# A new finishing stage between the attention and the scan, and loads and small products moved out of the scan's start

### What is the reference?

```python
x = _layernorm(x + _L0_gnn_ref(...))   # five rounds of a gated graph convolution
x = _layernorm(x + _L1_gnn_ref(...))   # graph convolutions on groups of nodes
x = _layernorm(x + _L2_gnn_ref(...))   # attention over the neighbours; ends with a normalisation and gelu
x = _layernorm(x + _L3_gnn_ref(...))   # the scan below

def step(h, i):                        # scan over the 128 nodes
    x = jnp.take(h_e, i, axis=1)
    x_par = jnp.einsum('bj,bjd->bd', row, h)          # row: node i of the normalised, transposed adjacency
    iou = x @ W_ioux.T + b_ioux + x_par @ W_iouh.T + b_iouh
    r, z = jnp.split(iou, 2, axis=1)
    r, z = (jax.nn.sigmoid(r), jax.nn.sigmoid(z))
    hc = jnp.tanh(x @ W_coux.T + b_coux + x_par * r @ W_couh.T + b_couh)
    h_new = z * x_par + (1.0 - z) * hc
```

### What was edited?

The near coefficients are loaded and multiplied during attention, the product on GpSimd. The finishing stage transposes X where it lies, with eight psum banks in place of four; two of each eight graphs are normalised on GpSimd, half of the layout copies go to VectorE, and each engine takes its parts in a staggered order. The scan's weights, biases, first inverse degrees, first two blocks of coefficients, first cut of the edges and the products of between are made in this stage. The scan's large buffers use the space of hn. Six of the first block's eight gate products stand behind the base sums.

```diff
 graph_attention (now also given near_adj, near_inverse, near_coefs)
+        @block.sync
+        def _(sp):
+            sp.wait_ge(near_cleared, 1)
+            for m in range(P // S):
+                part, width = slice(m * S, (m + 1) * S), min(REACH, P - m * S)
+                sp.dma_start(near_adj[part, :, 0:width], dram["adj_nm"][part, :, m * S:m * S + width]).then_inc(near_in, 16)
+                sp.dma_start(near_inverse[part, 0:width]..., dram["inverse_n"][m * S:m * S + width]...).then_inc(near_in, 16)
+            sp.wait_ge(near_ready, 1)
+            sp.dma_start(near_coefs, near_inverse[:]).then_inc(near_out, 16)
+            sp.wait_ge(near_out, 16)
...
+            nc.gpsimd.memset(near_adj[:], 0.0)
+            nc.gpsimd.memset(near_inverse[:], 0.0).then_inc(near_cleared, 1)
             for i in range(ITERATIONS):
                 in_turn(i, (0, bar), (4, invert), (2, widen))
+                if i == TILES:
+                    pool.wait_ge(near_in, 16 * 2 * (P // S))
+                    nc.gpsimd.tensor_tensor(near_inverse[:], near_inverse[:], near_adj[:].rearrange("p b q -> p q b"),
+                                            ALU.mult).then_inc(near_ready, 1)
 finish_attention
-            for it in range(0, ROUNDS):
-                for s in range(2):
...
-                    sp.dma_start(staged[:, s], X[:, part, :]).then_inc(staged_in[s], 16)
-                    sp.dma_start(x_kept[:, part, :], X[:, part, :]).then_inc(kept, 16)
+        PART = 8
+        PARTS_OF = B // PART
+        ON_POOL = 2
+        @block.sync
+        def _(sp):
+            for n in range(S):
+                sp.dma_start(ahead["inverse_group"][n * GB:(n + 1) * GB],
+                             inverse_t.rearrange("(b g) i -> b g i", g=NG)).then_inc(between_in, 16)
+            sp.dma_start(ahead["between"][:], dram["adj_between"]).then_inc(between_in, 16)
+            def keep_part(c):
+                sp.wait_ge(normed, c + 1)
+                sp.wait_ge(normed_pool, c + 1)
+                part = slice(c * PART, (c + 1) * PART)
+                sp.dma_start(x_kept[:, part, :], X[:, part, :]).then_inc(kept, 16)
+            load_inverse(sp, dram, ahead["inverse_fm"], 0, ahead["inverse_in"])
+            for name, source in (("wx", "L3_wx"), ("wh", "L3_wh"), ("bias_x", "L3_bx"), ("bias_h", "L3_bh"),
+                                 ("same_graph", "same_graph")):
+                sp.dma_start(ahead[name][:], dram[source]).then_inc(ahead["constants_in"], 16)
+            load_coefs(sp, near_coefs, ahead["coefs"], 0, ahead["coefs_in"])
+            load_coefs(sp, near_coefs, ahead["coefs"], 1, ahead["coefs_in"])
+            for c in range(PARTS_OF):
+                keep_part(c)
+            sp.wait_ge(ahead["constants_in"], 16 * 5)
 ScalarE
+            def bend(c):
+                part = hn[:, c * PART:(c + 1) * PART, :]
+                nc.scalar.activation(part, part, ACT.Gelu).then_inc(gelu_ready, 1)
+            def normalise(c):
+                act.wait_ge(shift_ready, c + 1)
+                for b in range(ON_POOL, PART):
+                    part = X[:, c * PART + b, :]
+                    one = nc.scalar.activation(part, part, ACT.Identity, bias=shift[:, c, b:b + 1], scale=rstd[:, c, b:b + 1])
+                one.then_inc(normed, 1)
+            def lay(c):
+                act.wait_ge(turned, 2 * c + 1)
+                nc.scalar.copy(x_fm[:, :, c * PART:c * PART + 4], ps[:, 2 * (c % 4), :]...).then_inc(laid_act, 1)
+            for i in range(ITERATIONS):
+                in_turn(i, (0, bend), (2, normalise), (3, lay))
 GpSimd
+            def scale(c):
...
+            def normalise(c):
+                pool.wait_ge(shift_ready, c + 1)
+                for b in range(ON_POOL):
+                    part = X[:, c * PART + b, :]
+                    one = nc.gpsimd.tensor_scalar(part, part, rstd[:, c, b:b + 1], shift[:, c, b:b + 1], ALU.mult, ALU.add)
+                one.then_inc(normed_pool, 1)
+            for i in range(ITERATIONS):
+                in_turn(i, (0, scale), (0, normalise))
+                if 2 <= i < 2 + S:
+                    cut_edges(nc, ahead["adj_span"], adj, keep, 0, i - 2, ahead["span_cut"])
+                if i == 5:
+                    pool.wait_ge(between_in, 16 * (S + 1))
+                if 5 <= i < 5 + SPAN // S - 1:
...
+                            nc.gpsimd.tensor_tensor(part, part, columns, ALU.mult).then_inc(ahead["between_ready"], 1)
 VectorE
+            def measure(c):
...
+                nc.vector.tensor_scalar(shift[:, c], mv[:, c, :, 0], -1.0, None, ALU.mult).then_inc(negated, 1)
+            def lay(c):
+                dve.wait_ge(turned, 2 * c + 2)
+                nc.vector.tensor_copy(x_fm[:, :, c * PART + 4:(c + 1) * PART], ps[:, 2 * (c % 4) + 1, :]...).then_inc(laid_dve, 1)
+            for i in range(ITERATIONS):
+                in_turn(i, (0, measure), (3, lay))
 TensorE
+            for c in range(PARTS_OF):
+                pe.wait_ge(normed, c + 1)
+                pe.wait_ge(normed_pool, c + 1)
...
+                        one = nc.tensor.transpose(ps[:, 2 * (c % 4) + k, b * P:(b + 1) * P], X[:, c * PART + 4 * k + b, :],
+                                                  consts["identity"][:])
 gated_scan (its first loads, waits, edge cuts and the six products of between are gone)
+            sp.wait_ge(kept, 16 * 8)
             load_kept(0)
...
-                for chunk in range(8):
+                for chunk in range(8) if span else (0, 4):
                     gates_of_x(span * BLOCKS, chunk, (R[0], Z[0]))
...
                 turn_base(NG - 1)
+                for chunk in () if span else (1, 5, 2, 6, 3, 7):
+                    gates_of_x(span * BLOCKS, chunk, (R[0], Z[0]))
```

More of the change, by code:

```diff
@@ L99, in store_joints, with load_coefs, load_inverse, cut_edges @@
                          X[node:node + k, graphs, :]).then_inc(stored, 16)
+def load_coefs(sp, near_coefs, coefs, block, landed):
+    for s in range(S):
+        rows = FIRST_OF[s + 1] - FIRST_OF[s]
+        sp.dma_start(coefs[:, block % 2, FIRST_OF[s]:FIRST_OF[s + 1]].rearrange("p q b -> p (q b)"),
+                     near_coefs[block * S + s, s + 1:REACH, :].rearrange("q b -> (q b)").unsqueeze(0)
+                     .broadcast_to([P, rows * B])).then_inc(landed[block % 2], 16)
+def load_inverse(sp, dram, inverse_fm, span, landed):
+    sp.dma_start(inverse_fm[:].rearrange("p i b -> p (i b)"),
+                 dram["inverse_n"][span * SPAN:(span + 1) * SPAN, :].rearrange("i b -> (i b)").unsqueeze(0)
+                 .broadcast_to([P, SPAN * B])).then_inc(landed, 16)
+def cut_edges(nc, adj_span, adj, keep, span, part, cut):
+    graphs, nodes = slice(part * S, (part + 1) * S), slice(span * SPAN, (span + 1) * SPAN)
+    nc.gpsimd.tensor_tensor(adj_span[:, graphs], adj[:, graphs, nodes],
+                            keep[:, nodes].unsqueeze(1).broadcast_to([P, S, SPAN]), ALU.mult).then_inc(cut, 1)
 def load_joints(sp, dram, x_in, pair, x_ready):
@@ L1114, in graph_attention @@
         block = ctx.enter_context(nc.Block())
+        @block.sync
[4 more added lines that the diff above has]
+                sp.dma_start(near_adj[part, :, 0:width], dram["adj_nm"][part, :, m * S:m * S + width]).then_inc(near_in, 16)
+                sp.dma_start(near_inverse[part, 0:width].rearrange("p q b -> p (q b)"),
+                             dram["inverse_n"][m * S:m * S + width].rearrange("q b -> (q b)").unsqueeze(0)
+                             .broadcast_to([S, width * B])).then_inc(near_in, 16)
+            sp.wait_ge(near_ready, 1)
+            sp.dma_start(near_coefs, near_inverse[:]).then_inc(near_out, 16)
+            sp.wait_ge(near_out, 16)
         @block.scalar
@@ L1282, in _, with finish_attention @@
                 in_turn(i, (1, score_pairs), (3, mix), (0, turn_x), (2, turn_att))
-def finish_attention(nc, dram, X, hn, x_fm, consts, x_kept, near_coefs):
+def finish_attention(nc, dram, X, adj, keep, hn, x_fm, consts, x_kept, kept, ahead, inverse_t, near_coefs):
     with ExitStack() as ctx:
@@ L1293, in sem @@
             return ctx.enter_context(nc.semaphore(name))
[L1295 to L1304, removed]
+        PART = 8
+        PARTS_OF = B // PART
+        ON_POOL = 2
+        stats = sb("stats3", [P, PARTS_OF, PART, 6])
+        mv = sb("mv3", [P, PARTS_OF, PART, 2])
+        rstd = sb("rstd3", [P, PARTS_OF, PART])
+        shift = sb("shift3", [P, PARTS_OF, PART])
+        ps = ctx.enter_context(nc.psum_tensor("ps3", [P, 8, 512], F32))
         gelu_ready = sem("gelu_ready")
@@ L1309, in finish_attention, with in_turn @@
         moments_ready = sem("moments3_ready")
-        var_eps = sem("var_eps3")
         rstd_ready = sem("rstd3_ready")
[L1312 to L1315, removed]
+        shift_ready = sem("shift3_ready")
+        negated, var_eps = sem("mean_negated"), sem("var_eps3")
+        normed, normed_pool = sem("normed3"), sem("normed3_pool")
         turned = sem("turned3")
```

(138 more changed lines are left out.)

54 lines of the change are left out of this document (15 added, 39 removed).

### Where does the old version spend its time?

One profiled execution on the slowest core, in us unless ns is written; L12 is line 12 of the kernel. 1 busy time (PEld: TensorE's weight loads), 2 busy tenths in 40 slices (PEclk: granted clock), 3 DMA queues, 4 the chain that ended last, 5 costly groups with the idle time before them and its releaser, 6 DMA issues. The chain is left out here.

```text
span 1251.8 us, 22143 instructions
## 1 busy us (share of the span) xinstructions
PE 996.1 (80%) x7285; PEld 668.0 (53%) x7285; DVE 859.2 (69%) x2850; ACT 490.2 (39%) x1142; POOL 541.0 (43%) x803
## 2 busy tenths in 40 slices
PE   8999999999999999959019951559868857966792
PEld 4666565656656656647017741436545645645561
DVE  3576877777777777754207989067777777777776
ACT  3444444444444444423007757523313322331331
POOL 2333444443435343410115645335736654573552
PEclk9999999999999999979559975665665666576655
DMA  4020201111111111000000005733543333544331
GB/s 156 1 72 10 66 22 45 34 35 52 35 47 37 45 43 25 11 20 1 16 24 1 1 1 151 260 106 98 119 130 80 93 78 118 118 108 131 65 72 45
DMA packets 74359, 80.43 MB, mean 64 GB/s; under 512 B 31108, under 2 KB 51332, under 8 KB 73732
## 3 DMA queue, kind: packets, MB, share of 16 engines
q1 hardware_dynamic: 72084, 78.06, 23.1%
q10 hardware_dynamic: 2160, 0.96, 0.3%
HBM read 59.22 MB, written 10.56 MB: 56 GB/s over the span
## 5 line engine op out<-in xcount | busy, mean ns | idle before, releaser
L400 POOL TENSOR_TENSOR zh<-z,h 128x512 f32<-128x512 f32 x64 | 96.8, 1513 | 218.3 <-ACT z L335 218.3
L1859 PE MATMUL ps<-x_near,wh 128*32 128x64 f32 x2048 | 76.9, 293 | 63.3 <-DVE x_near L1744 59.9
L539 DVE TENSOR_TENSOR n<-n,z 128x512 f32<-128x512 f32 x80 | 71.7, 896 | 51.2 <-ACT n L345 50.9
L529 DVE SCALAR_TENSOR_TENSOR n_pre<-ps,b_hh,r 128x512 f32<-128x512 f32 x80 | 59.6, 745 | 65.3 <-ACT r L333 65.3
L333 ACT ACTIVATE r<-ps,b_rz 128x512 f32<-128x512 f32 x80 | 55.0, 687 | 118.4 <-PE ps L675 118.4
L1859 PEld LDWEIGHTS ps<-x_near,wh 128*32 128x32 f32 x2048 | 48.6, 147 | 92.2 <-DVE x_near L1744 85.0
L1645 ACT ACTIVATE ps<-ps,bias 128x64 f32<-128x64 f32 x128 | 37.1, 290 | 152.5 <-PE ps L1859 152.3
L1708 POOL TENSOR_TENSOR sums<-sums,far 128x256 f32<-128x256 f32 (+7 forms) x116 | 88.0, 758 | 14.7 <-DVE sums L1802 14.7
L335 ACT ACTIVATE z<-ps,b_rz 128x512 f32<-128x512 f32 x80 | 55.0, 687 | 82.2 <-PE ps L679 82.2
L1692 POOL TENSOR_TENSOR x_near<-x_near,coefs 128x64 f32<-128x64 f32 x124 | 43.8, 353 | 95.1 <-DVE x_near L1744 54.6
L675 PE MATMUL ps<-agg_sb,w_both 128*128 128x512 f32 x160 | 83.0, 600 | 0.0
(11 more groups left out here) (219 smaller groups left out, 2426.1 us busy)
## 6 DMA issues: line engine op xcount, KB each, us to landing
coefs<-near_coefs SPq DMA_DIRECT2D x16, 320.0 KB, 6.9
coefs<-near_coefs SPq DMA_DIRECT2D x16, 288.0 KB, 7.1
h_in<-in_x_fm SPq DMA_DIRECT2D x16, 256.0 KB, 3.9
x_rows<-in_x_nm SPq DMA_DIRECT2D x16, 256.0 KB, 4.0
adj<-in_adj_nm SPq DMA_DIRECT2D x16, 256.0 KB, 3.1
X<-in_x_nm SPq DMA_DIRECT2D x8, 512.0 KB, 4.4
staged<-X SPq DMA_DIRECT2D x8, 512.0 KB, 3.2
x_kept_scratch<-X SPq DMA_DIRECT2D x8, 512.0 KB, 4.4
```

The source lines that it names most:

```text
L400: nc.gpsimd.tensor_tensor(zh[:, s, :], z[:, s, :], src[:, s, :], ALU.mult).then_inc(zh_ready, 1)
L529: nc.vector.scalar_tensor_tensor(out=n_pre[:, s, :], in0=ps[:, HN[s], :], scalar=b_hh[:, 2:3], in1=r[:, s, :], op0=ALU.add, op1=ALU.mult). ...
L539: nc.vector.tensor_tensor(n[:, s, :], n[:, s, :], z1[:, s, :], ALU.mult).then_inc(n_scaled, 1)
L1859: one = nc.tensor.matmul(ps[rows, bank, column], wh[:, which, rows], moving, start=False, stop=True, skip_group_check=True)
```

### What were the times without the change?

| what | us |
|---|---|
| median of three runs | 1248.81 |
| the profiled execution, its time | 1253.64 |
| the profiled execution, its span | 1251.8 |
| finishing stage, first instruction (timeline, GpSimd clear) | 748.15 |
| finishing stage, first addition on VectorE (timeline) | 750.74 |
| scan, first piece in the chain that ended last | 801.77 |
| VectorE busy of 20 us, 700 to 720 us (attention) | 19.30 |
| VectorE busy of 20 us, 780 to 800 us (finishing) | 1.40 |
| granted TensorE clock, share of full speed, 740 to 795 us | 0.50 to 0.51 |

### What happened to the run time?

Run time went down by 1.0%.

The changed kernel took 1236.39 us, the median of four runs (1234.36 to 1240.75), beside 1249.7 us for the kernel before (1246.35 to 1253.48). The ratio is 0.9897, with a 95% interval of 0.9858 to 0.9937. That is 13.3 us less. The profiled execution took 1240.75 us, with a span of 1237.9 us, against 1251.8 us before.

A forecast was written before the change was run, and what follows sets the result against it. The prediction took transfers to bound the finishing stage before and VectorE after, and loads the scan's start; 6.5 us from the stage plus 9.5 from the start less 1 in the attention gave 15 us, so 1233 us, range 1225 to 1241.

The forecast's parts named there:

- a queue of small loads set the stage's end: Finishing stage before: 32 small near-coefficient loads ahead of the staged copies made TensorE wait 34.0 us for the first copy.
- the stage would end 6.5 us earlier: Finishing stage: with staged copies and near loads gone, it ends at about 794 us instead of about 800.6.
- VectorE would set the stage's pace: Finishing stage: VectorE's own work of 27.9 us, plus negation, layout copies and gaps, ends at 785.5 us.
- what follows up to the last copy: Finishing stage behind VectorE: scale 2.1 us, six normalisations 2.4, eight transposes 3.4 and a copy 0.7.
- The scan's start, forecast at some 14 us for 23.6: Scan's start: loads gone, leaving base products 5.3 us, turns 3.3, gates 3.9, hand-overs about 1.5; 9.5 us less.
- the gates at 3.9 us: Scan's start: products of x with the gates' weights, six of eight behind the transposes, counted at 3.9 us.
- the turns at all their 3.3 us: Scan's start: transposes of what the base products (sums of earlier states over the edges) give, counted at 3.3 us.
- The attention, forecast at 1 us longer: Attention: two clears, 32 loads and one GpSimd product of 128x704 added, about 1 us lost.
- VectorE waiting for GpSimd: Attention: VectorE sets its pace and may wait for GpSimd once or twice, about 1 us lost.
- 6.5 + 9.5 - 1 = 15 us: Whole kernel: gain of 6.5 us in the finishing stage and 9.5 in the scan's start, less 1 in the attention.
- The way named to the other side: GpSimd beside busy VectorE slows both by half, stage 15 us later, attention 5 us longer: 1254 us; slower, chance 0.02.

### Why was the prediction right, and where it was not?

**The main cause.** Two waits for transfers went away. One is in the scan's start, whose loads are now issued and land while the finishing stage computes. With the loads and first products put back there, the start was 24.3 us instead of 11.4 and the kernel took 1245.28 us instead of 1236.39; with only the products put back the start was 15.9 us and the kernel took 1234.62 us. So the loads' place is worth 8.4 us. The rest of the start's 12.2 us is work that changed place: with the products back, the start was 4.5 us longer and the stage 4.6 us shorter (24.3 us is 0.7 more than the start of the kernel before, so the two parts add up to 12.9). The other wait is in the finishing stage, where 32 small loads stood ahead of its own copies. With only the near coefficients moved, in the kernel before, the stage took 47.0 us instead of 53.9; in the changed kernel it took 47.4.

**That a queue of small loads set the stage's end: right.** The wait of up to 34.0 us for the first staged copy was read as the reason. That copy was issued 9.6 us after its part had been normalised. Moving these loads alone shortened the stage by 6.9 us, as much as the whole change did. That they must be moved under the new order too is not shown: there no transpose waits for a transfer, and no run left the small loads in the new stage.

**That the stage would end 6.5 us earlier: right in size, wrong in its reason.** The forecast said that VectorE would set the stage's pace once the copies were gone, and that step failed. GpSimd was given the normalisation of two graphs in eight, the edge cuts and the products of between besides the scales, and was busy 9.48 of 10 us from 770 to 780 us and again from 780 to 790 us, where VectorE had fallen to 6.34. Its groups in the changed kernel, 742 to 811 us (count, busy us and mean ns, idle before), are the sum that the forecast lacks:

```profile
L1421 POOL TENSOR_TENSOR rstd<-mv,minus_half 128x8 f32<-128x8 f32 x8 | 14.0, 1746 | 0.6
...
L1430 POOL TENSOR_SCALAR X<-X,rstd,shift 128x128 f32<-128x128 f32 x16 | 11.2, 709 | 0.8
...
L120 POOL TENSOR_TENSOR adj_span<-adj,keep 128x256 f32<-128x256 f32 x8 | 5.8, 725 | 0.0
...
L1445 POOL TENSOR_TENSOR between<-between,inverse_group 128x128 f32<-128x128 f32 x6 | 2.6, 457 | 0.0
...
L1419 POOL TENSOR_TENSOR mv<-mv,eps 128x8 f32<-128x8 f32 x8 | 2.6, 324 | 7.5 <-DVE mv L1459 7.5
L1424 POOL TENSOR_TENSOR shift<-shift,rstd 128x8 f32<-128x8 f32 x8 | 2.4, 297 | 0.6
```

They add up to 38.6 us; VectorE's three groups are 28.3 us, and 35.3 with its negations (1.5 us) and layout copies (5.5 us). VectorE was done with the last part's moments at 785.8 us; GpSimd took them up at 789.92 us. With GpSimd's products placed after its scales, the last normalisation started 4.5 us earlier. With those products taken out of the stage, it took 42.8 us. So the new order of the stage, in which TensorE reads X directly and three engines share the work, did bring some 4 us beyond the moving of the loads (42.8 against 47.0), and the products that were put into the stage took them back. I had added up VectorE's row and left GpSimd's unadded. That the size came out is luck: VectorE was done 35.8 us after the attention's end where the forecast had 37.6 (785.5 - 747.9), GpSimd took up the last part 3.9 us after that where the forecast had nothing, what follows up to the last copy took 7.4 us for 8.6, and the hand-over to the scan 0.3 us for 1.2. These four cancel. With the products out of the stage, GpSimd followed VectorE at once, as the forecast had assumed, and the stage was 4.6 us shorter than forecast.

**The scan's start, forecast at some 14 us for 23.6: right, mis-sized by 2.6 us.** It was 11.4 us. I had counted the gates at 3.9 us and the turns at all their 3.3 us.
**The attention, forecast at 1 us longer: too little.** It was 2.6 us longer. VectorE waiting for GpSimd was the right term, but another was missing. The weights, which ScalarE's queue loads at the attention's start, landed 2.2 us later beside the near loads; with the near loads held back until the weights were there, these landed as before and the attention was 1.2 us shorter. Another 1.2 us stand where GpSimd's product of 128x704 runs. The timeline of VectorE in the changed kernel and then in the kernel before shows one small instruction that does the same work in both:

```profile
735.39 0.69 DVE L1259 TENSOR_REDUCE top<-score 128x4 f32<-128x512 f32 x1
736.11 1.35 DVE L1261 SCALAR_TENSOR_TENSOR lower<-top 128x4 f32<-128x4 f32 x1
```

```profile
734.27 0.69 DVE L1217 TENSOR_REDUCE top<-score 128x4 f32<-128x512 f32 x1
734.99 0.16 DVE L1219 SCALAR_TENSOR_TENSOR lower<-top 128x4 f32<-128x4 f32 x1
```

It took 1.35 us for 0.16 and ended at 737.46 us; the product had run from 735.42 to 737.44 us. The interval between two of GpSimd's scales grew there from 5.14 to 6.34 us. This was not tested with the product taken away. The last 0.2 us of the 2.6 have no cause that a run showed; the two clears, which now stand ahead of GpSimd's first mask, were left in place in every run that moved the near loads.

**The rest of the scan, which the forecast left as it was: it was 2.5 us longer in the two profiles, and this is not the change.** The scan's step code is the same in all kernels, and it took between 424.1 and 429.4 us in the eight profiles, nearly in step with the granted clock of the execution. Three kernels with the whole change, but for an order or a place, took 424.1 to 424.9 us at a clock of 0.806 to 0.807:

| kernel | clock | scan behind its start, us |
|---|---|---|
| changed, all gate products ahead | 0.807 | 424.5 |
| changed, products put back | 0.806 | 424.1 |
| before, near coefficients moved | 0.806 | 424.3 |
| changed, products after scales | 0.806 | 424.9 |
| before | 0.803 | 426.4 |
| changed, near loads behind weights | 0.800 | 428.6 |
| changed | 0.797 | 428.9 |
| changed, loads and products back | 0.796 | 429.4 |

The profiled execution of the changed kernel was one at a low clock (0.797), and its time, 1240.75 us, was the highest of its four. This also bounds what one run can say: differences under some 5 us were read from the marks inside the traces.

**The sum.** 6.5 + 9.5 - 1 = 15 us was forecast, which from 1248.8 us gives 1233.8 and was stated as 1233 us; 13.3 us were measured by the medians. In the two profiles the stage gave its 6.5 us, the start gave 2.7 us more than thought, the attention cost 1.6 us more, it began 0.3 us earlier, and the rest of the scan took 2.5 us more by the clock: 15 + 2.7 - 1.6 + 0.3 - 2.5 = 13.9 us, the difference of the two spans. The way named to the other side was that GpSimd beside a busy VectorE would slow both by half, and that the moved loads would cost the attention 5 us. VectorE's three groups in the stage were not slowed (28.3 us for 27.9). GpSimd's pairs of normalisations were, in part: 1.9 us beside a VectorE addition and 0.9 us without one. The attention lost 2.6 us, about half of it to the loads.

### What carries over to other kernels?

Loads that need no result of the stage before should be issued while that stage computes, and not at a stage's start; and a queue's order matters as much as its load, since 32 small loads ahead of one copy held that copy back by 9.6 us and the whole stage by 7 us. When work is moved into a stage, add up every engine's row there and not only the busiest one's: the engine that is given the extra work may become the one that ends last, as GpSimd did here, and then moving products forward gains nothing. A time that comes out as forecast does not show that the forecast's reason holds: in this stage four errors cancelled, and only the marks of each engine showed it. Judge a change of a few us by marks inside the trace, when the same code elsewhere in the kernel varies by 5 us with the clock.

### What did the runs show of the hardware?

A short VectorE instruction can be held by a GpSimd one: a 128x4 instruction of the attention took 1.35 us for 0.16 while GpSimd's product of 128x704 ran, and ended 0.02 us after it. The finishing stage has the reverse. The timeline of the changed kernel, GpSimd's and VectorE's rows:

```profile
767.99 1.93 POOL L1430 TENSOR_SCALAR X<-X,rstd,shift 128x128 f32<-128x128 f32 x2
...
778.41 0.88 POOL L1430 TENSOR_SCALAR X<-X,rstd,shift 128x128 f32<-128x128 f32 x2
```

```profile
768.46 1.21 DVE L1452 TENSOR_TENSOR X<-X,hn 128x1024 f32<-128x1024 f32 x1
...
778.28 1.65 DVE L1455 BATCH_NORM_STATS2 stats<-X 128x6 f32<-128x128 f32 x8
```

Two normalisations on GpSimd took 1.93 us while VectorE added two tiles from on-chip memory, and 0.88 us beside its statistics, which read one. The Trainium skill, page "SBUF — State Buffer", section "Who interferes with whom", says that a VectorE instruction with two inputs in on-chip memory contends with a GpSimd instruction that reads it, and that one with at most a single such input does not, unless it runs in one of VectorE's two-port performance modes. The traces agree: the held instructions are GpSimd's normalisations beside an addition of two such inputs, and the 128x4 instruction, which has two such inputs too, while a reduction of one input kept its 0.69 us beside the same GpSimd product.

Loads on ScalarE's queue were slowed by loads on SyncE's: the first use of the six weight matrices came 4.3 us after their first issue without company and 6.5 us with it. The Trainium skill, page "DMA: Bandwidth & Descriptors", section "Issuing engines are not separate DMA queues", says that transfers started by different engines run on the same DMA engines and interleave with each other; the distances measured here agree with that.

TensorE's clock had the larger part in what an order was worth. Sixteen gate matmuls in a row took 3.75 us at a granted clock of 0.50, the 1.2 GHz level, 234 ns each; twelve behind the base products took 1.34 us at 1.00, 112 ns each. The first four, which open the scan, took 298 ns each at 0.50, so not all of the distance between 298 and 112 is the clock. With six more gate products ahead of them, the clock rose among the first 64 base matmuls, which then took 2.35 us for 3.57; the late order gained 0.8 us in all.
